# A long convolution's result and gate kept in DRAM, with more room for Toeplitz blocks in SBUF

## What was changed

`x2` is stored to DRAM group by group from two stages, by ScalarE's queue, and each group of `x2` and of `y` is read back just before the loop needs it. The SBUF that `x2T` took goes to Toeplitz blocks: 6 (`toep_front`) + 8 (`toep_middle`) are loaded in the first stage, 2 (`toep_late`) after it, so that every block has its own place. The loop's weights and buffers take the place of `toep_front`: `raw` is loaded after the sixth block of the convolution, and split after the convolution. The stores of `y` are issued by ScalarE, from four stages. `mod1` (the modulation rows of a group) has two buffers.

```diff
-    EARLY, LATE = 8, 2
+    FRONT, MIDDLE, LATE = 6, 8, 2
+    STAGES = 4
...
+        x2_dram = nc.dram_tensor("gate_rows", [P, TOK], F32)
-        x2T = sb("x2T", [P, TOK])
-        y_stage = [sb(f"y_stage{i}", [P, 2 * length]) for i in range(2)]
+        stage = [sb(f"stage{i}", [P, GT]) for i in range(2)]
...
-                mod1 = sb0("mod1", SEQ * 2 * P)
+                mod1 = [sb0(f"mod1_{i}", SEQ * 2 * P) for i in range(2)]
...
+            y_stage = stage + [sb1(f"stage{i}", GT) for i in range(2, STAGES)]
...
         def fill_stage(engine, cg):
             engine.wait_ge(S["conv_mm"], cg + 1)
-            if cg >= 2:
-                engine.wait_ge(y_out[cg % 2], 16 * (cg // 2))
+            if cg < 2:
+                engine.wait_ge(x2_out[cg], 16 + 16 * NG // 2)
+            if cg >= STAGES:
+                engine.wait_ge(y_out[cg % STAGES], 16 * (cg // STAGES))
...
-            sp.dma_start(raw_sb, raw).then_inc(S["raw_in"], 16)
...
             def load_mod1(s):
-                sp.wait_ge(S["h_s"], s)
-                sp.dma_start(mod1[:, :], mod_rows(0, 2, s)).then_inc(S["mod1_in"], 16)
+                sp.wait_ge(S["h_s"], s - 1)
+                sp.dma_start(mod1[s % 2][:, :], mod_rows(0, 2, s)).then_inc(mod1_in[s % 2], 16)
...
-            for cg in range(EARLY):
-                load_mod1(P1_LAG + cg)
-                load_toeplitz(cg)
-            with sp.Fori(P1_LAG + EARLY, NG) as s:
-                load_mod1(s)
-            sp.wait_ge(S["zx2_s"], NG)
+            for s in range(P1_LAG, NG):
+                load_mod1(s)
+                load_toeplitz(s - P1_LAG + FRONT if s - P1_LAG < MIDDLE else s - P1_LAG - MIDDLE)
+            for cg in range(NG - P1_LAG - MIDDLE, FRONT):
+                load_toeplitz(cg)
             sp.wait_ge(S["xv_s"], NG + 1)
-            for cg in range(EARLY, EARLY + LATE):
+            for cg in range(FRONT + MIDDLE, NCG):
                 load_toeplitz(cg)
-            for cg in range(NCG):
-                if cg + EARLY + LATE < NCG:
-                    sp.wait_ge(S["conv_mm"], cg + 1)
-                    load_toeplitz(cg + EARLY + LATE)
-                store_y(cg)
-            sp.wait_ge(S["conv_mm"], NCG)
+            sp.wait_ge(S["conv_mm"], FRONT)
+            sp.dma_start(raw_sb, raw).then_inc(S["raw_in"], 16)
             sp.dma_start(xin3, x_tok[:, 0:TILES, :]).then_inc(S["xin_in"], 16)
             sp.dma_start(mod3[:, :], mod_rows(2, 3, 0)).then_inc(S["mod3_in"], 16)
             for i in range(2):
-                sp.wait_ge(y_out[i], 16 * NCG // 2)
+                sp.wait_ge(x2_out[i], 16 + 16 * NG // 2)
+            sp.dma_start(x2_now[:, :], x2_dram.ap()[:, 0:GT]).then_inc(S["x2_in"], 16)
+            for i in range(STAGES):
+                sp.wait_ge(y_out[i], 16 * NCG // STAGES)
+            sp.dma_start(y_now[:, :], y_dram.ap()[:, 0:GT]).then_inc(S["y_in"], 16)
-            load_y(0, 1, "y_in0")
-            load_y(1, 3, "y_in1")
             sp.dma_start(down_raw, downs).then_inc(S["down_in"], 16)
-            load_y(3, NG, "y_in2")
             def load(s):
+                sp.wait_ge(S["yx_s"], s + 1)
+                sp.dma_start(y_now[:, :], y_dram.ap()[:, ds((s + 1) * GT, GT)]).then_inc(S["y_in"], 16)
+                sp.dma_start(x2_now[:, :], x2_dram.ap()[:, ds((s + 1) * GT, GT)]).then_inc(S["x2_in"], 16)
...
-                    act.activation(x2T[:, ds((s - 3) * GT, GT)], bank[3][:, :], ACT.Identity,
+                    act.wait_ge(x2_out[1 - odd], s * 8 - (8 if odd else 16))
+                    act.activation(stage[1 - odd][:, :], bank[3][:, :], ACT.Identity,
                                    bias=C("short_b")[:, 0:1]).then_inc(S["x2_s"], 1)
...
+                if has(s, 3, loop):
+                    act.wait_ge(S["x2_s"], s - 2)
+                    act.dma_start(x2_dram.ap()[:, ds((s - 3) * GT, GT)], stage[1 - odd][:, :]).then_inc(x2_out[1 - odd], 16)
...
             for cg in range(0, NCG, 2):
                 fill_stage(act, cg)
-                act.activation(y_stage[0][:, :], CB[cg % 4][:, :], ACT.Copy).then_inc(S["y_act"], 1)
+                act.activation(y_stage[cg % STAGES][:, :], CB[cg % 4][:, :], ACT.Copy).then_inc(S["y_act"], 1)
+                if cg > 0:
+                    store_y(cg - 1)
+                store_y(cg)
+            store_y(NCG - 1)
+            act.wait_ge(S["raw_in"], 16)
+            l12, ups = slice(0, 2 * ff), slice(2 * ff, raw_w)
+            act.activation(w_hi[:, l12], raw_sb[:, l12], ACT.Copy, scale=C("post_w"))
+            act.activation(w_hi[:, ups], raw_sb[:, ups], ACT.Copy)
+            act.activation(w_hi[:, raw_w:], ident, ACT.Identity, scale=0.0, bias=gate_diff[:, :]).then_inc(S["w_hi_s"], 1)
...
+            split_weights()
...
-                    dve.tensor_tensor(yx[:, :], y_all[:, ds(s * GT, GT)], x2T[:, ds(s * GT, GT)], ALU.mult).then_inc(S["yx_s"], 1)
+                    dve.tensor_tensor(yx[:, :], y_now[:, :], x2_now[:, :], ALU.mult).then_inc(S["yx_s"], 1)
...
-                pe.wait_ge(toep_in[slot_of(cg)], 16 * (cg // (EARLY + LATE) + 1))
+                pe.wait_ge(toep_in[cg], 16)
```

More of the change, by code:

```diff
@@ L71, in adaln_block @@
     QUAD = 4
-    EARLY, LATE = 8, 2
-    assert batch * QUAD == P and CG == 2 * QUAD and EARLY + LATE <= NCG <= 2 * EARLY + LATE
+    FRONT, MIDDLE, LATE = 6, 8, 2
+    STAGES = 4
+    assert batch * QUAD == P and CG == 2 * QUAD and FRONT + MIDDLE + LATE == NCG
     assert length == 2 * P and SEQ == 2 and ff % FFC == 0 and FW <= P
@@ L97, in adaln_block @@
         l3_sb = sb("l3_sb", [FW, FFC * P])
-        w_hi = sb("w_hi", [P, split_w], F32R)
-        w_lo = sb("w_lo", [P, split_w], F32R)
         res = sb("res", [P, TOK])
-        x2T = sb("x2T", [P, TOK])
-        xv = sb("xv", [P, P * NT])
-        y_all = xv[:, :]
         toep_w = CG * 2 * P
-        y_stage = [sb(f"y_stage{i}", [P, 2 * length]) for i in range(2)]
+        stage = [sb(f"stage{i}", [P, GT]) for i in range(2)]
         stats = sb("stats", [P, TILES * 6])
@@ L120, in sb1 @@
                 return early.enter_context(nc.sbuf_tensor(name, [P, width], dt))
-            toep_early = sb1("toep_early", EARLY * toep_w)
+            toep_front = sb1("toep_front", FRONT * toep_w)
+            xv = sb1("xv", P * NT)
+            scratch = xv[:, :]
+            toep_middle = sb1("toep_middle", MIDDLE * toep_w)
             with ExitStack() as phase1_only:
@@ L134, in adaln_block @@
             toep_late = sb1("toep_late", LATE * toep_w)
+            y_stage = stage + [sb1(f"stage{i}", GT) for i in range(2, STAGES)]
+        w_hi = sb("w_hi", [P, split_w], F32R)
+        w_lo = sb("w_lo", [P, split_w], F32R)
+        raw_t = sb("raw_t", [P, raw_w])
+        raw_sb = raw_t[:, :]
+        xin, y_now, x2_now = (sb(n, [P, GT]) for n in ("xin", "y_now", "x2_now"))
+        mod3 = sb("mod3", [P, SEQ * 3 * P])
+        assert 2 * split_w + raw_w + 3 * GT + SEQ * 3 * P <= FRONT * toep_w
         hid_hi, hid_lo = (sb(f"hid_{h}", [P, RING * GT], F32R) for h in ("hi", "lo"))
@@ L140, in adaln_block @@
         mlp = sb("mlp", [FW, FFC * GT])
-        yx, y2, znorm, xin, ffoT, cent2 = (sb(n, [P, GT]) for n in ("yx", "y2", "znorm", "xin", "ffoT", "cent2"))
+        yx, y2, znorm, ffoT, cent2 = (sb(n, [P, GT]) for n in ("yx", "y2", "znorm", "ffoT", "cent2"))
         hn2 = znorm
         zT, h2T, h2T1, h2T0 = ([sb(f"{n}_{h}", [P, GT], F32R) for h in ("hi", "lo")] for n in ("zT", "h2T", "h2T1", "h2T0"))
-        mod3 = sb("mod3", [P, SEQ * 3 * P])
         g_now = sb("g_now", [P, 2 * SEQ])
@@ L157, in adaln_block @@
         P1_LAG = 4
-        wmod_at = TOK - raw_w - 6 * P
+        wmod_at = FRONT * toep_w - 6 * P
         filt_at = wmod_at - 2 * length - HW
-        filt_r, time = (x2T[:, filt_at + i * length:filt_at + (i + 1) * length] for i in range(2))
-        filt_p = x2T[:, wmod_at - HW:wmod_at]
+        filt_r, time = (toep_front[:, filt_at + i * length:filt_at + (i + 1) * length] for i in range(2))
+        filt_p = toep_front[:, wmod_at - HW:wmod_at]
         filt = filt_p[:, P - 1:P - 1 + length]
-        assert filt_at >= GT
@@ L166, in adaln_block @@
-        decay = [y_all[:, i * length:(i + 1) * length] for i in range(poles)]
+        assert filt_at >= (FRONT - 1) * toep_w
+        decay = [scratch[:, i * length:(i + 1) * length] for i in range(poles)]
         mod_at = poles * length
[L168 to L171, removed]
@@ L172, in adaln_block @@
-        win_sb = y_all[:, mod_at + (MOD + 11) * P:mod_at + (MOD + 14) * P]
-        raw_sb = x2T[:, TOK - raw_w:TOK]
-        wmod_sb = x2T[:, TOK - raw_w - 6 * P:TOK - raw_w]
+        mod_sb = scratch[0:batch, mod_at:mod_at + MOD * P]
+        bias2 = scratch[0:batch, mod_at + MOD * P:mod_at + (MOD + 3) * P]
+        sign = scratch[0:batch, mod_at + (MOD + 3) * P:mod_at + (MOD + 5) * P]
+        taps_row = scratch[:, mod_at + (MOD + 5) * P:mod_at + (MOD + 11) * P]
+        win_sb = scratch[:, mod_at + (MOD + 11) * P:mod_at + (MOD + 14) * P]
```

(83 more changed lines are left out.)

## The computation

```python
mod = (silu(c) @ wmod).reshape(32, 6, 1, 128)        # sa, ca, ga, sb, cb, gb (ga, gb kept away from 0)
h = layernorm(x) * (1 + ca) + sa
# mixer
z = rmsnorm(h, pre_norm_w) @ in_proj_w.T             # 128 -> 384
x2, x1, v = split(causal_conv3(z, short_w) + short_b, 3)
filt = sum(residues * exp(log_poles * t))            # one filter of 256 taps per channel
xv = x1 * v
y = (causal_conv(xv, filt) + xv * D_skip) * x2
y = y @ out_proj_w.T + h
zm = rmsnorm(y, post_norm_w)
x = x + ga * (y + (gelu(zm @ l1_w.T) * (zm @ l2_w.T)) @ l3_w.T)
h = layernorm(x) * (1 + cb) + sb
# one of two experts per token, and a shared one, each relu(h @ w1 + b1) @ w2 + b2, hidden 512
x = x + gb * (expert(h) + shared(h))
```

## Where the time went without the edit

| what | value |
|---|---|
| median of 3 runs | 678.28 us (677.72 to 680.19) |
| profiled execution: time, span | 677.7 us, 675.9 us |
| mean granted TensorE clock | 0.967 |
| busy: TensorE, VectorE, ScalarE, GpSimd | 600.0, 508.8, 396.4, 230.9 us |
| chain that ended last, shares: TensorE, DMA, VectorE | 68%, 12%, 10% |
| split of the weights: ScalarE's three copies (L446, L447, L449) | 0.854, 1.466, 0.385 us |
| split of the weights: GpSimd's three subtractions (L856), VectorE's two (L643, L644) | 1.316 us each; 0.914, 0.287 us |

### Profiler output for the unedited kernel

The page is one execution under the profiler, slowest core; times in us unless marked ns, Lnnn a source line. Parts: engine busy times, 40 slices in busy tenths (PEclk is TensorE's granted clock), DMA queues, the critical chain, the costliest instruction groups (busy, mean ns, idle before and its releaser), DMA issues.

```text
span 675.9 us, 11124 instructions
## 1 busy us (share of the span) xinstructions
PE 600.0 (89%) x3062; PEld 425.1 (63%) x3062; DVE 508.8 (75%) x1079; ACT 396.4 (59%) x913; POOL 230.9 (34%) x249
## 2 busy tenths in 40 slices
PE   1399999986634599999999999999999999999997
PEld 0144444444423477778777787777877778777775
DVE  4888788710012589898898988989889888898884
ACT  6266777850113157565576665767657666575655
POOL 1554554520002044341442414524245142451430
PEclk9999999998875799999999999999999999999999
DMA  7835561009856101101011110110100101101001
GB/s 223 233 102 160 170 197 52 31 10 347 282 181 264 40 0 40 32 26 52 16 39 31 39 39 17 38 44 26 39 29 25 54 16 39 31 23 54 16 0 31
DMA packets 50704, 52.15 MB, mean 77 GB/s; under 512 B 1840, under 2 KB 47744, under 8 KB 50432
## 3 DMA queue, kind: packets, MB, share of 16 engines
q1 hardware_dynamic: 50688, 51.95, 24.1%
HBM read 43.28 MB, written 8.67 MB: 77 GB/s over the span
## 4 chain that ended last, share of the span: by engine, by line
PE 68%; DMA 12%; DVE 10%; issue 4%; ACT 3%; POOL 1%; SPq 1%; DVEq 0%; ACTq 0%; POOLq 0%
PE bank L988 30%; PE bank L1006 19%; PE bank L1058 6%; DMA convolved<-y_stage 5%; PE bank L919 5%; DMA mod<-modulation 5%; PE bank L909 4%; PE bank L1023 2%; DVE res L650 2%; DVE hid L722 1%; DVE res L659 1%; DVE hid_lo L329 1%; DMA modulation<-xv 1%; DMA xv<-convolved 1%; PE bank L942 1%
## 5 line engine op out<-in xcount | busy, mean ns | idle before, releaser
L329 DVE TENSOR_TENSOR hid_lo<-hid,hid_hi 128x512 fp32r<-128x512 f32 x176 | 150.4, 861 | 26.2 <-ACT hid_hi L516 23.9
L515 ACT ACTIVATE hid<-bank,w_sb 128x512 f32<-128x512 f32 x112 | 76.8, 686 | 77.5 <-PE bank L988 71.7
L919 PE MATMUL bank<-hT,win_taps 128*128 128x512 f32 (+2 forms) x192 | 89.2, 601 | 0.0
L988 PE MATMUL bank<-h2T_hi,w_hi 128*128 128x512 f32 x208 | 86.3, 415 | 1.6 <-DVE h2T_lo L725 1.5
L988 PE MATMUL bank<-h2T_hi,w_lo 128*128 128x512 f32 x208 | 82.3, 396 | 0.0
L988 PE MATMUL bank<-h2T_lo,w_hi 128*128 128x512 f32 x208 | 82.3, 396 | 0.0
L1006 PE MATMUL bank<-hid_hi,w_down_hi 128*128 128x512 f32 x192 | 80.5, 419 | 1.0 <-DVE hid_lo L329 0.3
L821 POOL TENSOR_SCALAR rstd<-mv 128x4 f32<-128x4 f32 x32 | 7.3, 230 | 206.0 <-DVE mv L673 205.9
L821 POOL TENSOR_SCALAR rms<-sumsq 128x4 f32<-128x4 f32 x32 | 8.7, 273 | 197.9 <-ACT junk L524 184.9
L516 ACT ACTIVATE hid_hi<-bank,w_sb 128x512 fp32r<-128x512 f32 x112 | 76.3, 681 | 0.0
L1006 PE MATMUL bank<-hid_hi,w_down_lo 128*128 128x512 f32 x192 | 75.7, 394 | 0.0
(11 more groups left out here) (115 smaller groups left out, 1182.7 us busy)
## 6 DMA issues: line engine op xcount, KB each, us to landing
toep_early<-filter SPq DMA_DIRECT2D x14, 1024.0 KB, 6.9
mod<-modulation SPq DMA_DIRECT2D x16, 384.0 KB, 3.5
mod<-modulation SPq DMA_DIRECT2D x16, 256.0 KB, 3.8
convolved<-y_stage SPq DMA_DIRECT2D x16, 256.0 KB, 3.7
xin<-x SPq DMA_DIRECT2D x16, 256.0 KB, 2.8
out<-res SPq DMA_DIRECT2D x16, 256.0 KB, 2.3
xv<-convolved SPq DMA_DIRECT2D x1, 3328.0 KB, 15.2
toep_late<-filter SPq DMA_DIRECT2D x2, 1024.0 KB, 7.9
```

The costliest lines, as they stand in the source:

```text
L329: engine.tensor_tensor(ring(hid_lo, k), ring(hid, k), ring(hid_hi, k).bitcast(F32), ALU.subtract).then_inc(S["lo_pool" if k in LO_POOL els ...
L515: act.activation(ring(hid, k), UB[q % 4][:, :], ACT.Relu, bias=bias)
L919: i = pe.matmul(by_sequence(dst[:, :])[:, :, lag:], win_taps[:, at:at + P], by_sequence(h[:, :])[:, :, 0:length - lag], start=lag == 0, st ...
L988: i = pe.matmul(dst, w[:, column:column + width], x[:, :], start=first, stop=last)
```

## Forecast, written ahead of the run

TensorE was taken to bound the first stage and loop, and transfers the old convolution. 678.3 - 21 (convolution to out projection, 33 us for 54.7) - 3 (first stage) = 654; predicted 655 us, range 645 to 667.

## Timing with the edit

The edit saved 3.8% of the run time.

| | before | after |
|---|---|---|
| median | 678.66 us (677.72 to 680.19, 4 runs) | 652.84 us (652.32 to 653.86, 4 runs) |
| profiled execution: time, span | 677.7, 675.9 us | 652.98, 651.2 us |
| convolution, from its first matmul to the first of the out projection | 54.7 us | 35.7 us |
| ahead of it (first stage) | 150.2 us | 143.6 us |
| behind it (loop) | 471.1 us | 471.9 us |

The ratio is 0.9619, with a 95% interval of 0.9597 to 0.9641. The three stretches add up to the difference of the spans: 6.6 + 19.0 - 0.9 = 24.7 us.

What follows compares the result with a forecast made beforehand.

Steps and rivals of the forecast that it cites:

- The convolution at TensorE's pace, 24 us plus 2: Convolution: 16 blocks at an estimated 1.5 us make 24 us, plus about 2 for transfers that still collide.
- A queue of its own for the stores: Convolution: stores get four stages and their own queue, so copies stop waiting; part of 21 us less, not sized alone.
- 7 us from the convolution's end to the out projection: Behind the convolution: copy, store, load and product take about 6 us, and the weights' split ends with them or 1 us later.
- the weights' split: Behind the convolution: ScalarE 2.7, then GpSimd 3.9 us, about 7 us after the last store, beside the chain.
- 3 us from the first stage: First stage: without the weights' load and split at its start, and with double-buffered modulation rows, an estimated 3 us less.
- The way it could have gone slower: First stage and convolution: ScalarE's store issues at 2.58 us each add 14 and 17 us, giving 685 us; slower 0.07.
- The loop, taken as unchanged: Loop of 16 groups after the convolution: fills TensorE until the end and stays as it was.

## Afterwards

### Why the prediction was right

The prediction gave 655 us, and the kernel took 652.84 us, 25.8 us less than before. The main cause is that the convolution got 19.0 us shorter, because TensorE hardly waits in it for slow transfers any more: its waits between the blocks fell from 13.5 to 2.5 us. Two parts of the change share that. With eight Toeplitz blocks read during the convolution, as before, in place of two, the kernel took 662.86 us, 10.0 more than the changed kernel; with two stages for the result in place of four it took 664.03 us, 11.2 more; with both taken back 674.62 us, 21.8 more. So each is worth about half, and they add up. Reads that compete make a store land late (6 to 9 us with the six reads beside it, 3.8 to 7.9 us beside the two late blocks and the weights' load, 2.2 us with none), and with two stages the next copy waits for that landing. A part of the two stages' share may be ScalarE's order of issues: it issued the store of block 1 only behind its own next copy, 5.9 us after the block had been copied. That was not tested apart.

The granted clock adds some: the convolution's first block, which the chain passes through, took 2.83 us before at 0.50 (1.2 GHz) and 1.55 us after at 1.00 (2.4 GHz), 1.3 of the 19.0 us. The prediction did not speak of it.

Point by point:

- **The convolution at TensorE's pace, 24 us plus 2 (the prediction's term).** Measured 24.9 us. Right, but closer than it was argued: stores still landed in 3.8 to 7.9 us beside the two late blocks and the weights' load, and only the four stages hid it. With two stages the 16 blocks took 34 us.
- **A queue of its own for the stores, named as one of three reasons.** It gave nothing as it was tried: the kernel before with its stores moved to ScalarE's queue took 678.03 us against 677.74; what ScalarE's order took away in that run, by issuing one store 5.1 us late, is not known. The prediction listed depth (four stages), residence (14 blocks in SBUF) and queue without weighing them; the sum held, the credit for the queue is not borne out. Whether four stages on the old queue would do as well was not tried.
- **7 us from the convolution's end to the out projection.** Too small: TensorE waited 10.8 us. VectorE's last copy started 2.0 us after the last matmul (168.43 to 170.45), when the store that had its stage landed, and the weights' split was on the path, where the prediction had it end with the store and read or 1 us later. The prediction took the split's subtractions at their old durations; beside GpSimd's, VectorE's first one took 2.02 us (0.91 before) and the product 1.74 us (0.70). With the product put ahead of the split, and GpSimd's part behind it, the product took 0.69 us, the stretch from the last copy to the out projection fell from 8.8 to 6.4 us, and the kernel took 650.93 us, 1.9 less by the medians and 3.4 less in its two runs at a like clock.
- **3 us from the first stage.** Too small: 6.6 us. With the modulation rows loaded a step later, as before, the kernel took 656.33 us, so loading them early is worth 3.5 us: VectorE's loop had waited some 4 us a step for them and ran a little slower (7.4 us a step) than TensorE needed (7.0). The rest, some 3 us, is at the start, where TensorE's first transposes moved from 26.77 to 23.49 us: the weights' load (1.1 MB, 9.3 us) is no longer ahead of the first modulation rows in the queue, and the split is gone from three engines. This last part is read from traces: with the rows loaded late the transposes started early as well, at 23.01 us. No run took the weights' load or the split back to the start.
- **The way it could have gone slower, stores that cost ScalarE 2.58 us each to issue.** It did not come: an issue took 0.35 to 0.38 us by the median, and TensorE was busy 50.00 of 50 us in the first stage. The 2.58 us was a long issue on the sync queue, of a store right behind three reads of 1 MB; another took 4.72 us, but the median of the 16 stores there was 0.36 us too, and the step took one long row for the price of all.
- **The loop, taken as unchanged.** 0.9 us longer in the trace, with 4 MB more to read (`x2`); a difference of 1 us between single traces was not followed up.

The two misses, 3.8 us too little time behind the convolution and 3.6 us too little gain in the first stage, cancelled each other. That the forecast came within 2.2 us is luck; without it, the time would still have been in the range of 645 to 667 us.

VectorE's slow subtractions have a reason that the traces bear out. While GpSimd subtracted, from 174.20 to 178.57 us, three VectorE operations with both inputs in SBUF took 2.02, 1.35 and 1.74 us; with the product put ahead, it took 0.69 us, a subtraction that had started 0.23 us ahead of GpSimd's kept its 0.91 us, and a sum with one input in PSUM took 0.69 us beside GpSimd's. The Trainium skill's page "SBUF — State Buffer", section "SBUF: two separate sides", says that VectorE and GpSimd share one pair of ports as an exclusive lock, taken for a whole instruction, and that a VectorE operation with two SBUF inputs needs it against a GpSimd operation that reads SBUF. These durations agree.

### What to carry to other kernels

A stage that stores a result and reads its operands at once is priced by the time a store needs to land beside those reads (here 6 to 9 us, against 2.2 us alone), and there are two remedies, here worth about half each: moving the reads to a stretch where the DMA engines have room, and enough stages that nobody waits for the landing. Another issuing queue added nothing here, and an engine that issues stores between its own copies can hold a finished one back (here by 5.1 and 5.9 us). Work that is moved off a busy stretch lands somewhere: look at whether it stands ahead of the first operation of the next stage, and on which engine it runs beside another.

### What the runs showed of the hardware

- A store of 256 KB took 2.15 us with the DMA engines free. With 1 MB reads in flight it took 6.2 to 10.8 us in the chain of the kernel before, from the same queue, and 6.3 to 9.1 us in two runs that issued it from another queue.
- Issuing such a store cost ScalarE 0.35 to 0.38 us by the median, at most 1.25 us, and the sync queue once 4.72 us behind reads; with 16 of them issued by ScalarE in the first stage, TensorE was busy 50.00 of 50 us.
- A VectorE subtraction of 128x672 from SBUF took 2.02 us beside GpSimd subtractions where it had taken 0.91 us; started 0.23 us ahead of them it kept its 0.91 us, and with one input in PSUM an operation beside them kept its 0.69 us.
- The same first block of 32 matmuls took 2.83 us at a granted clock of 0.50 and 1.55 us at 1.00.
